# Degree counts of a gated message pass: one product of 256 columns and a reduction in place of four products of 64

### What does this kernel compute?

```python
msg_in = jnp.concatenate([h[src], h[dst], e], axis=-1)
messages = jax.nn.silu(msg_in @ w1 + b1) @ w2 + b2
gates = jax.nn.sigmoid(msg_in @ wg + bg)
messages = messages * gates
agg = jax.ops.segment_sum(messages, dst, num_segments=n)
deg = jax.ops.segment_sum(jnp.ones((dst.shape[0],), h.dtype), dst, num_segments=n)
agg = agg / jnp.maximum(deg, 1.0)[:, None]
```

### What does the change do?

The products with `ones_b` are no longer made pair by pair. After the messages of the batch's second pair, one product multiplies the ones by all four chunks of `hot_b`, 256 columns, into the columns 64 to 319 of the bank. Each chunk thus has its own 64 counts. VectorE adds the four with one reduction into the tile `tally`, and a separate function, called one step later, adds `tally` to `scratch`. Two semaphores, `tallied` and `counts_added`, are new. The matrix of ones, the bank and the number of steps stay.

```diff
--- before.py
+++ after.py
@@ -972,12 +972,13 @@
             hot_b_ready, split, we_placed = sem("hot_b_ready"), sem("split"), sem("we_placed")
             pre_ready, silu_ready, msg_ready = sem("pre_ready"), sem("silu_ready"), sem("msg_ready")
             hot_ready, hotT_ready, added = sem("hot_ready"), sem("hotT_ready"), sem("added")
+            tally, tallied, counts_added = sb("tally", [1, 2, W]), sem("tallied"), sem("counts_added")
             ended, go = sem("ended"), sem("go")
             load_self, _, _, turn_self, copy_self, multiply_self, take_self, self_sems = self_parts(
                 sem, x_sb, w_self, w_neigh, b, bank[7], flat(cur[:, 0:GROUP, :]))
             SELF_AT = {16 + 8 * g: g for g in range(NG)}
             per_round = [*self_sems, *ids_in, *looks_kept, looks_made, *ea64_in, *relr_in, *q_in, ea_turned, made, s_turned, m_made, summed, eaT_ready, sig_ready, sT_ready,
-                         hot_b_ready, pre_ready, silu_ready, msg_ready, hot_ready, hotT_ready, added]
+                         hot_b_ready, pre_ready, silu_ready, msg_ready, hot_ready, hotT_ready, added, tallied, counts_added]
             PRE = [bank[0], bank[1]]
             SEG = [bank[2], bank[3]]
             EAT, ST, M = bank[4], bank[5], bank[6]
@@ -1136,14 +1137,14 @@
                             pe.wait_ge(hot_ready, b + 1)
                             pe.wait_ge(hot_b_ready, b + 1)
                             reach(pe, added, b - 1)
+                            reach(pe, tallied, b - 1)
                         for c in range(2):
                             j = 2 * k + c
-                            pe.matmul(SEG[b % 2][:, 0:W], msg[:, q % 2, c, :], hot[:, u, j, :],
+                            mm = pe.matmul(SEG[b % 2][:, 0:W], msg[:, q % 2, c, :], hot[:, u, j, :],
                                       start=(j == 0), stop=(j == J - 1), skip_group_check=True)
-                        for c in range(2):
-                            j = 2 * k + c
-                            mm = pe.matmul(SEG[b % 2][:, W:2 * W], ones_b[:, :], hot_b[:, u, j, :],
-                                           start=False, stop=(j == J - 1), skip_group_check=True)
+                        if k == PAIRS - 1:
+                            mm = pe.matmul(SEG[b % 2][:, W:W + J * W], ones_b[:, :], hot_b[:, u, :, :].rearrange("p j n -> p (j n)"),
+                                           start=False, stop=True, skip_group_check=True)
                         mm.then_inc(summed, 1)
 
                     with rounds_of(pe) as rr:
@@ -1272,10 +1273,16 @@
                     def add(b, start):
                         dve.wait_ge(summed, (b + 1) * PAIRS)
                         reach(dve, added, b)
+                        reach(dve, counts_added, b - 1)
                         to = acc[:, bass.ds(start, W)]
-                        dve.tensor_tensor(to, to, SEG[b % 2][:, 0:W], ALU.add)
+                        dve.tensor_tensor(to, to, SEG[b % 2][:, 0:W], ALU.add).then_inc(added, 1)
+                        dve.tensor_reduce(tally[:, b % 2, :], SEG[b % 2][0:1, W:W + J * W].rearrange("a (j n) -> a n j", j=J), AX, ALU.add).then_inc(tallied, 1)
+
+                    def add_counts(b, start):
+                        dve.wait_ge(tallied, b + 1)
+                        reach(dve, counts_added, b)
                         to = scratch[0:1, bass.ds(start, W)]
-                        dve.tensor_tensor(to, to, SEG[b % 2][0:1, W:2 * W], ALU.add).then_inc(added, 1)
+                        dve.tensor_tensor(to, to, tally[:, b % 2, :], ALU.add).then_inc(counts_added, 1)
 
                     with rounds_of(dve) as rr:
                         for i in range(NQ + 8):
@@ -1296,9 +1303,12 @@
                                 if b % 8 == 0:
                                     values = loaded_starts(mybir.EngineType.DVE, base[0:1, b:b + 8])
                                 add(b, values[b % 8])
+                            if 0 <= i - 8 < NQ and (i - 8) % PAIRS == PAIRS - 1:
+                                add_counts((i - 8) // PAIRS, values[(i - 8) // PAIRS % 8])
                             if i < NQ and i % (LG * PAIRS) == LG * PAIRS - 2:
                                 make_looks(i // (LG * PAIRS))
                         dve.wait_ge(added, NB)
+                        dve.wait_ge(counts_added, NB)
                         next_windows(dve, windows)
                         dve.wait_ge(windows, rr * 3 + 6)
                         next_round(dve, rr)
```

### What does the profiler show before the change?

How to read it: one execution, slowest core, us unless ns; L and a number is a source line. 1 busy time by engine, 2 the same in 40 slices (tenths; PEclk the granted TensorE clock), 3 DMA queues, 4 the chain that set the end, 5 groups by cost and what they waited for, 6 DMA issues and landing times. The chain is left out here.

```text
span 2477.6 us, 43000 instructions
## 1 busy us (share of the span) xinstructions
PE 1830.1 (74%) x13175; PEld 1428.9 (58%) x13175; DVE 1394.8 (56%) x4667; ACT 1022.2 (41%) x2643; POOL 968.6 (39%) x995
## 2 busy tenths in 40 slices
PE   5787778778777499995267888943688889397792
PEld 4577666666666366775155566742466668265462
DVE  5566666666666899984174444532754445613306
ACT  2444444444444666652015555620265556301202
POOL 4656665556563000002516666244266661300000
PEclk8899998899999699997569998965689999699896
DMA  6655555565561255443322111024221110344340
GB/s 190 177 163 173 171 161 153 161 179 168 162 182 51 92 182 184 158 170 126 69 73 56 38 37 38 18 75 94 58 57 37 37 39 14 120 178 180 119 178 29
DMA packets 154957, 281.76 MB, mean 114 GB/s; under 512 B 28583, under 2 KB 98221, under 8 KB 151444
## 3 DMA queue, kind: packets, MB, share of 16 engines
q1 hardware_dynamic: 114990, 196.63, 24.0%
q0 software_dynamic: 35456, 79.88, 12.2%
q10 hardware_dynamic: 4278, 2.42, 0.4%
HBM read 228.82 MB, written 50.00 MB: 113 GB/s over the span
## 5 line engine op out<-in xcount | busy, mean ns | idle before, releaser
L1082 POOL DMA_INDIRECT gated_rows<-p_tab,src_idx x416 | 426.6, 1026 | 298.9 <-DVE gated_pre L1252 181.9
L1444 POOL DMA_INDIRECT ring<-table,src_idx x384 | 375.8, 979 | 313.3 <-POOLq L2243 127.3
L2161 PE MATMUL bank<-counts,mean_xs 128*128 128x416 bf16 (+2 forms) x1350 | 221.8, 324 | 64.1 <-DVE mean_xs L1769 64.1
L1252 DVE TENSOR_TENSOR gated_pre<-bank,gated_rows 128x512 f32<-128x512 f32 x208 | 142.2, 684 | 181.4 <-remote 94.2
L1111 PE MATMUL bank<-gated_wide_q,gated_comb 128*128 128x256 f32 x832 | 240.6, 416 | 1.5 <-issue 1.5
L1180 ACT ACTIVATE gated_sig<-gated_pre 128x512 f32<-128x512 f32 x208 | 131.1, 630 | 201.3 <-DVE gated_pre L1252 166.2
L2161 PEld LDWEIGHTS bank<-counts,mean_xs 128*128 128x128 bf16 x1350 | 126.7, 98 | 150.3 <-issue 69.4
L1619 PEld LDWEIGHTS bank<-attention_counts,h_sb 128*128 128x128 f32 x900 | 163.6, 197 | 75.0 <-issue 12.4
L1607 PE MATMUL bank<-attention_wide_a,scratch 128*128 128x300 f32 x448 | 170.9, 465 | 48.1 <-issue 31.2
L1619 PE MATMUL bank<-attention_counts,h_sb 128*128 128x232 f32 (+1 forms) x900 | 200.4, 351 | 7.9 <-DVE attention_counts L1673 3.0
L1608 PE MATMUL bank<-attention_wide_b,scratch 128*128 128x400 f32 x448 | 201.1, 533 | 0.0
(11 more groups left out here) (406 smaller groups left out, 3925.5 us busy)
## 6 DMA issues: line engine op xcount, KB each, us to landing
counts<-count_tabs SPq DMA_DIRECT2D x16, 2675.0 KB, 9.3
scratch<-in_edge_attr_dram SPq DMA_DIRECT2D x51, 512.0 KB
count_tabs<-mean_counts SPq DMA_DIRECT2D x8, 2675.0 KB, 10.7
gated_relr<-rel_rows SPq DMA_DIRECT2D x104, 128.0 KB
gated_ids<-id_rows SPq DMA_DIRECT2D x26, 512.0 KB
gated_wide_q<-q_tab SPq DMA_DIRECT2D x208, 64.0 KB
attend_hot_lo<-low_hots SPq DMA_DIRECT2D x52, 256.0 KB, 3.0
gated_ea<-in_edge_attr_dram SPq DMA_DIRECT2D x51, 256.0 KB
```

The source lines that it names most:

```text
L1082: pool.indirect_dma_start(out=rows[:, q % TICKS, c, :], out_offset=None, in_=p_tab, in_offset=bass.IndirectOffsetOnAxis(ap=src_idx[:, b, j ...
L1252: dve.tensor_tensor(flat(pre[:, q % 2, :, :]), PRE[q % 2][:, :], flat(rows[:, q % TICKS, :, :]), ALU.add).then_inc(pre_ready, 1)
L1444: pool.indirect_dma_start(out=rows[:, n % RING, j, :], out_offset=None, in_=table, in_offset=bass.IndirectOffsetOnAxis(ap=src_idx[:, gathe ...
L2161: mm = pe.matmul(BANKS_D[k % ND][:, 0:width], xs[:, m // 3, m % 3, :], counts[:, s % 2, m // 3, at:at + width], start=(m == 0), stop=(m == ...
```

### What were the times without the change?

| | before |
|---|---|
| median of 3 runs | 2471.95 us |
| profiled execution, its own time | 2479.35 us |
| profiled execution, span | 2477.6 us |
| mean granted TensorE clock | 0.865 of full speed |
| TensorE matmul busy | 1830.1 us (74%) |
| TensorE weight load busy | 1428.9 us (58%) |
| VectorE busy | 1394.8 us (56%) |
| ScalarE busy | 1022.2 us (41%) |
| GpSimd busy | 968.6 us (39%) |

### What was predicted before the run?

TensorE was taken as busiest but not full in the gated pass (425.0 of 540 us), idling on loads and the VectorE and ScalarE chain. 13 us gained, 3 us lost, about 10 us less: 2462 us, range 2438 to 2484.

### What happened to the run time?

New time over old: 1.0062, so slower.

The changed kernel takes 2495.22 us, the median of 13 runs (2484.74 to 2504.25), beside 2479.64 us for the kernel before (13 runs on the same chip, 2471.15 to 2489.12; the 2471.95 us from which the forecast counted is the median of three of them). The ratio is 1.0062, with a 95% interval of 1.0041 to 1.0082: slower by 0.6%, about 15 us, where 10 us less was forecast. The interval lies wholly above no change.

A forecast was written before the change was run, and what follows sets the result against it.

The forecast's parts named there:

- TensorE's saving: Gated pass: fewer count products give TensorE 18 to 36 us back over 104 batches, about half realised, 9 to 18 us.
- VectorE's addition: Gated pass: reduction adds 30 to 45 us of VectorE work, mostly hidden; 3 to 4 us counted, beside every fourth batch's comparisons.
- The wait of the second add: Second add on VectorE: its wait on the reduction is a whole step old and costs nothing.
- The way to the other side: VectorE paces most steps through silu and gating; nothing gained, about 2488 us; slower by over 0.3% given 0.2.
- "Remote" as late transfers: Gated pass: "remote" waits, 91.3 us on ScalarE and 58.1 on VectorE of 440 us, read as transfers with unnamed landing.

### Why was the prediction wrong?

The main cause of the measured loss is TensorE's part of the change as it was placed: one wide count product behind the second pair of each batch and none behind the first. With VectorE's part alone (the reduction and its semaphores, TensorE's products as before) the kernel took 2507.13 us, and with both parts 2522.2 us on the same chip, beside 2509.21 us for the kernel before. The work that TensorE was spared bought no time, and on this chip TensorE ran more of its time at the lower granted clock: the mean clock over the runs was 0.8524 with both parts, 0.8588 with VectorE's part alone, 0.8582 before, each known to about 0.001. How the placing leads to the loss is known only in part, as told below.

**TensorE's saving, "9 to 18 us" of 18 to 36 us: this is the step that failed.** The size of the work was right: the count products fell by 0.18 us a batch, at the low end of the forecast. The value was wrong in sign: with TensorE's part added to VectorE's, the kernel became 15.1 us slower. The forecast took the saving as worth half and at worst nothing, "where a transfer is late the time saved only lengthens the wait". It did not ask which steps the saving falls into, nor what idle time does to TensorE itself.

A batch takes two steps. In the even ones TensorE sums up the batch's first pair, and VectorE has its comparison of positions, its one-hot and, now, its reduction; in the odd ones TensorE sums up the second pair. Two products of 64 columns went out of the even steps. In the profiled executions TensorE's idle time there is 0.69 us a step before, 0.97 us with VectorE's part alone, and 1.14 and 1.20 us in two profiles of the changed kernel: some of the rise comes with VectorE's reduction, which cost no time, and the rest with the products taken out. The even step itself took 3.36, 3.59, 3.65 and 3.75 us. The odd steps, which carry the wide product, have 0.75 us of idle time before and 0.38 and 0.32 us in the changed kernel. With the wide product moved behind the first pair, the same work took 0.9996 of before (0.9976 to 1.0016).

Over all the runs, the kernels that had no count product behind the first pair lost: 1.0062 and 1.0056 as changed, 1.0034 (1.0012 to 1.0056) with the reduction done one step later. Those that had one there took 0.999 (VectorE's part alone), 0.9997 (the same with a short reduction), 0.9963 (two useless products of 64 columns behind the first pair and one behind the second), 0.9996 (the wide product there) and 1.0028 (one useless product of 192 columns there; 1.0004 to 1.0052). The last one, whose interval lies above no change, keeps this from being a rule.

**The clock, which the forecast left out.** The rows it rested on had no clock among them, though the page showed a mean of 0.865, and the stretches of 40 us between 80 and 760 us had 0.87 to 0.96, a mix of the two levels of 2.4 and 1.2 GHz (the clock's record in these traces holds only 1.00 and 0.50). In the profile of the changed kernel the clock is 1.00 until 376 us, TensorE has matmul records for only 0.73 us of the 4 us before that, and the next two stretches of 2 us run at 0.56 and 0.59:

```profile
370.00:372.00 2.00, 2.00 (x17) 1.85 (x16) 1.16 (x3) 0.70 (x2) 1.41 (x2) 1.00 0.48 115
372.00:374.00 2.00, 0.32 (x2) 0.00 (x0) 0.00 (x0) 0.08 (x1) 1.68 (x2) 1.00 0.60 176
374.00:376.00 2.00, 0.41 (x2) 0.20 (x2) 0.03 (x1) 0.68 (x2) 0.22 (x1) 1.00 0.30 94
376.00:378.00 2.00, 1.46 (x8) 1.49 (x9) 1.95 (x6) 0.63 (x3) 0.00 (x0) 0.56 0.00 0
378.00:380.00 2.00, 2.00 (x9) 1.72 (x9) 1.32 (x5) 1.31 (x4) 1.57 (x2) 0.59 0.04 11
```

In the last of them TensorE is busy throughout and starts 9 matmuls; in the first, at full clock, 17. Ahead of the 29 falls of the clock in this pass, TensorE has matmul records for 1.65 us of the last 4 us on average; over 100 to 700 us it has them for 465 of 600 us, which is 3.1 us of 4. By the Trainium skill ("TensorE: Matmul & The Clock Gate", "What's actually happening"), TensorE is slowed by default and its own activity is what releases it; the trace agrees, with the two levels and a fall after TensorE had nearly stopped. With three useless products of 64 columns a batch added to the changed kernel, the mean clock was 0.8634 beside 0.8570 for the kernel before, and the time 0.9963 of before (0.9945 to 0.9981), where the changed kernel had 1.0056 on another chip. That the clock is what made this kernel faster is not shown: the products also changed when TensorE's other work is done.

How much of the loss is the clock itself is only estimated. Between the profiled executions with VectorE's part alone and with both, the clock over 100 to 700 us is 0.94 and 0.89 on average, which is 60 us more at the lower level (0.05 x 2 x 600 us), and the pass is 16.1 us longer: 0.27 us for each. The clock means over the runs differ from before by 0.0058, which is 29 us more at the lower level in 2509 us; at 0.27 us each that is about 8 of the 13 to 15 us. This estimate rests on one pair of executions, and it may be too high, as a stall of TensorE can both lengthen the pass and lower the clock. Another estimate comes from the 26 runs of the kernel before on that chip: among them a clock lower by 0.01 goes with 6.4 us more (a straight line through them), and by that 0.0058 is about 4 us. And with one useless product of 192 columns a batch, and with the reduction a step later, the mean clock was that of before, while the time was 1.0028 and 1.0034 of before. So the placing costs something beyond the clock.

**VectorE's addition, "3 to 4 us".** The work was sized right: 0.405 us a batch (0.3 to 0.45 forecast), 26.5 us more VectorE work in 540 us. Its price was nothing that the runs can show: a ratio of 0.999 (0.9969 to 1.001, so at most about 2.5 us) with this part alone, and 0.9997 with the reduction cut to 64 elements, 0.205 us. It was not wholly in the shadow of TensorE's products, as forecast: in the profiled executions the even step grew from 3.36 to 3.59 us and the odd step shrank from 3.48 to 3.21 us.

**"The wait of the second add costs nothing."** It holds: that add shows 0.2 us of idle time in the changed kernel, and the kernel with VectorE's part alone, which has the same waits, loses nothing.

**The way to the other side.** The forecast named VectorE as the pacer through its added work, ending at 2488 us. The side was right, and that is luck, as the mechanism was not: VectorE's added work alone costs nothing that was measured.

**"Remote" as late transfers.** The forecast read these waits as loads whose landing the trace does not name, and among its rows was ScalarE's copy of the turned edge attributes, 91.3 us. In the code that copy waits for TensorE alone, and so does VectorE's gating of the message, which works on TensorE's message products; a late transfer could reach them only through TensorE. VectorE's idle time put down to "remote" at the gating was 49.2 us before, 73.9 us in the first profile of the changed kernel and 83.0 us in the second. It was 11.7 us with VectorE's part and a short reduction, 21.8 us with the three useless products, 23.6 us with VectorE's part alone and 45.5 us with the wide product behind the first pair, which all lost nothing; with one useless product of 192 columns it was 68.3 us, with the reduction a step later 58.5 us. In these single profiles every kernel slower than before has more of it than before, and every other has less.

The waits that differ are those for the message of a batch's first pair. Before there are 10 of them over 1.5 us; in the two profiles of the changed kernel 16 and 19, in the two other kernels with a ratio above 1, 15 each; in the kernels that lost nothing 3 to 10. For the second pair there are 0 to 5 in every kernel. The wide product stands behind these messages in TensorE's order, in the same step, so it isn't what they wait for directly. What holds TensorE up ahead of them stays open, and so does why the place of the wide product changes how often it happens.

### What carries over to other kernels?

Ask of a saving in which step it falls, and which engine sets that step's length: work taken from an engine where another one paces becomes idle time, and in this kernel the granted clock of TensorE fell after stretches in which it had been idle more than usual. Read the granted clock of the stretch beside the busy times before costing less TensorE work, and judge a change of half a per cent by many runs and their mean clock, not by two profiles. To test such a reading, give TensorE useless products back, or move the product without changing the work, and run the changed kernel beside each such test, on the same chip.

### What did the runs show that was not expected?

TensorE work that nobody reads made the kernel faster: with three more products of 64 columns a batch, 312 in all, the changed kernel took 0.9963 of before (0.9945 to 0.9981). Without them it had taken 1.0062 and 1.0056, the latter on another chip.

The end of a matmul record is modelled, and it seems that the matmul itself can end much later. In the timeline of the changed kernel (start, us, engine, line; idle time and releaser in brackets) the records of a transpose of the silu and of ScalarE's copy of it, and those of a message product and of the gating that uses it:

```profile
369.88 0.41 PE L1120 MATMUL bank<-ident,gated_silu 128*128 128x128 f32 x2
...
370.23 0.61 PE L1129 MATMUL bank<-gated_w,gated_siluT 128*128 128x128 f32 x4
...
374.49 0.37 ACT L1186 COPY gated_siluT<-bank 128x256 f32<-128x256 f32 x1 [2.40 <-remote]
...
375.97 0.42 DVE L1270 TENSOR_TENSOR gated_msg<-bank,gated_sig 128x256 f32<-128x256 f32 x1 [4.22 <-remote]
```

The product's record ends at 370.84 us. The next change of the semaphore that it raises stands at 375.94 us in the trace's events, and the gating starts 0.03 us later. ScalarE shows the same of the transpose: its record ends at 370.29 us, its semaphore changes at 374.47 us, and the copy starts 0.02 us later. The trace lacks some of these events (145 of the 208 changes of the first semaphore are in it), but two engines started just behind an event, and all 19 waits of over 1.5 us at the gating in this trace end within 0.06 us of a change of that semaphore. So TensorE time recorded as busy before such a wait, and "remote" as the releaser after it, may well be the same stall on TensorE; its cause was not found.
